# Row scatters issued in pairs behind VectorE's products, and a new order of the units

## The edit

Each pair of scatters but a chunk's first now waits on the chip for one VectorE product (`qk` or `pv`), the last one that the plan sees done when that pair begins. In the plan, a pair may begin only 3.0 us (`LAG`) after the end of the pair before. The urgencies and windows are other numbers, and so all engines may run their units in another order. No unit is added or taken away, and buffers and transfers stay as they are.

```diff
     def planned():
-        URG = {... ('sp', 'zero'): 3.9, ('dve', 'values'): -0.4, ('dve', 'sum'): 2.0, ('dve', 'mix'): -0.6,
-               ('pool', 'inv1'): 4.9, ('pool', 'inv2'): 2.9, ('pool', 'scatter'): 1.2, ('pool', 'gather'): 3.6,
-               ('act', 'exp'): 4.9, ('act', 'again'): 5.4, ('act', 'sil'): 4.8, ('act', 'yr'): -0.6, ('pe', 'sums'): 2.6,
-               ('pe', 'turn'): 3.6, ('pe', 'upR'): 4.5, ('pe', 'upS'): 6.4, ('pe', 'down'): 2.8}
-        AHEAD = {... 'inv2': 0.4, 'scatter': 1.5, 'turn': 0.2, 'back': 0.8, 'sums': 0}
+        URG = {... ('sp', 'zero'): 6.7, ('dve', 'values'): 2.0, ('dve', 'sum'): 2.5, ('dve', 'mix'): 1.6,
+               ('pool', 'inv1'): 6.1, ('pool', 'inv2'): 1.5, ('pool', 'scatter'): 3.4, ('pool', 'gather'): 1.9,
+               ('act', 'exp'): 3.9, ('act', 'again'): 3.6, ('act', 'sil'): 3.3, ('act', 'yr'): -1.5, ('pe', 'sums'): 4.4,
+               ('pe', 'turn'): 6.0, ('pe', 'upR'): 7.3, ('pe', 'upS'): 2.5, ('pe', 'down'): 0.6}
+        AHEAD = {... 'inv2': 0.8, 'scatter': 0.8, 'turn': 0.8, 'back': 3.0, 'sums': 1.5, 'xo': 0.2, 'tab': 0}
         HOP = .15
+        LAG = 3.0
...
                 put("pool", "scatter", ("scatter", c, q), (1.0 if q == 0 else 0) + 1.45 * QUAD,
-                    waits(("pos", c), ("share", c), ("ln2c", c, n // 2 - 1)))
+                    waits(("pos", c), ("share", c), ("ln2c", c, n // 2 - 1)) + ([(("scatter", c, q - 1), LAG)] if q else []))
...
-        return order, seq
-
-    ORDER, SEQ = planned()
+
+        products = sorted((end, key) for key, end in ends.items() if key[0] in ("qk", "pv") and key[2] < NH)
+        paced = {}
+        for c in range(CHUNKS):
+            for q in range(1, K * TILE[c] // QUAD):
+                at = ends["scatter", c, q] - 1.45 * QUAD - HOP
+                past = [key for end, key in products if end <= at]
+                if past:
+                    paced[c, q] = past[-1]
+        return order, seq, paced
+
+    ORDER, SEQ, PACED = planned()
...
                     nc.gpsimd.tensor_tensor(scatter_pause[:], zero[:, 0:1], zero[:, 1:2], ALU.add)\
                         .then_inc(s["scatter_pause"], 1)
+                if (c, q) in PACED:
+
+                    of, m, g = PACED[c, q]
+                    pool.wait_ge(s[of], NH * m + g + 1)
                 for m in range(QUAD * q, QUAD * (q + 1)):
```

More of the change, by code:

```diff
@@ L95, in planned @@
     def planned():
[L96 to L102, removed]
-              ('pe', 'turn'): 3.6, ('pe', 'upR'): 4.5, ('pe', 'upS'): 6.4, ('pe', 'down'): 2.8}
-        AHEAD = {'tr': 0.8, 'sil': 0.4, 'eo': 0, 'upR': 3.0, 'inv2': 0.4, 'scatter': 1.5, 'down': 0, 'upS': 0.2,
-                'scores': 0, 'gather': 0, 'block': 0, 'chain': 0.4, 'turn': 0.2, 'post': 3.0, 'back': 0.8, 'exp': 0,
-                'ln1b': 0.4, 'sums': 0, 'inv1': 0.8, 'sum': 0.4}
+        URG = {('sp', 'load'): 1.6, ('sp', 'result'): 3.3, ('sp', 'block'): 0.3, ('sp', 'zero'): 6.7,
+              ('sp', 'back'): 0.5, ('dve', 'ln1a'): 5.8, ('dve', 'scores'): 4.1, ('dve', 'values'): 2.0,
+              ('dve', 'sum'): 2.5, ('dve', 'chain'): 2.3, ('dve', 'eo'): -1.0, ('dve', 'xo'): -0.4,
+              ('dve', 'mix'): 1.6, ('dve', 'tab'): 6.5, ('pool', 'inv1'): 6.1, ('pool', 'inv2'): 1.5,
+              ('pool', 'scatter'): 3.4, ('pool', 'post'): 6.1, ('pool', 'gather'): 1.9, ('act', 'ln1b'): 1.3,
+              ('act', 'exp'): 3.9, ('act', 'chain'): 2.9, ('act', 'again'): 3.6, ('act', 'sil'): 3.3,
+              ('act', 'xrT'): 2.6, ('act', 'yr'): -1.5, ('pe', 'sums'): 4.4, ('pe', 'chain'): 1.6,
+              ('pe', 'turn'): 6.0, ('pe', 'upR'): 7.3, ('pe', 'upS'): 2.5, ('pe', 'down'): 0.6}
+        AHEAD = {'tr': 0.8, 'sil': 0.4, 'eo': 0, 'upR': 3.0, 'inv2': 0.8, 'scatter': 0.8, 'down': 0, 'upS': 0.2,
+                'scores': 0, 'gather': 0, 'block': 0, 'chain': 0.4, 'turn': 0.8, 'post': 3.0, 'back': 3.0, 'exp': 0,
+                'ln1b': 0.4, 'sums': 1.5, 'inv1': 0.8, 'sum': 0.4, 'xo': 0.2, 'tab': 0}
         HOP = .15
+        LAG = 3.0
         def diagonal(c, g):
```

## The program it belongs to

```python
x = x + tanh(g_xattn[0]) * attention(layernorm(x), ctx, ctx)   # softmax over 16 x 16 heads of a token
# feed-forward part, xf = layernorm(x), D = 128, H = 256, E = 8, K = 2
shared_out = (silu(xf @ sw1) * (xf @ sw3)) @ sw2
logits = xf @ router_w.T + experts_bias
rw, sel = top_k(logits, K)
rw = softmax(rw)
cw = (one_hot(sel, E) * rw[..., None]).sum(axis=1)
moe_out = einsum('te,teh,ehd->td', cw, silu(xf @ w1) * (xf @ w3), w2)
x = x + tanh(g_ffn[0]) * (moe_out + shared_out)
```

## Where the time went without the edit

| what | value |
|---|---|
| median of 3 runs | 657.74 us |
| the profiled execution: time, span | 659.49 us, 657.3 us |
| TensorE busy | 465.4 us (71%) |
| VectorE busy | 529.1 us (80%) |
| ScalarE busy | 253.1 us (39%) |
| GpSimd busy | 358.8 us (55%) |
| row scatters (`rows_in`), GpSimd | 128, 136.8 us busy |
| result posts (`ybuf`), GpSimd | 149, 164.9 us busy |
| chain that ended last: VectorE, TensorE, SyncE's queue, DMA, GpSimd | 45%, 14%, 13%, 7%, 5% |
| moved by DMA, mean rate | 93.30 MB, 142 GB/s |

### One profiled run, no edit

How to read it: one execution, slowest core, us unless ns; L and a number is a source line. 1 busy time by engine, 2 the same in 40 slices (tenths; PEclk the granted TensorE clock), 3 DMA queues, 4 the chain that set the end, 5 groups by cost and what they waited for, 6 DMA issues and landing times.

```text
span 657.3 us, 11405 instructions
## 1 busy us (share of the span) xinstructions
PE 465.4 (71%) x3058; PEld 396.3 (60%) x3058; DVE 529.1 (80%) x1296; ACT 253.1 (39%) x588; POOL 358.8 (55%) x363
## 2 busy tenths in 40 slices
PE   0046074619995989487979895979598889788762
PEld 0035044506883788266957883669468878678751
DVE  6997998999999989999889999978999965111231
ACT  1213214222743173427542652264417533244420
POOL 3012301550578457845777478767874777545551
PEclk9987595959897989699979997979989999899975
DMA  7310101134613651278616613895286246677894
GB/s 243 102 64 12 41 5 64 34 100 133 209 42 102 185 189 46 65 210 251 197 36 179 225 34 72 224 298 154 61 232 191 72 135 192 192 215 225 222 265 159
DMA packets 67980, 93.30 MB, mean 142 GB/s; under 512 B 11160, under 2 KB 38952, under 8 KB 67920
## 3 DMA queue, kind: packets, MB, share of 16 engines
q1 hardware_dynamic: 57040, 69.88, 35.9%
q0 software_dynamic: 10592, 22.70, 12.3%
q10 hardware_dynamic: 288, 0.00, 0.0%
HBM read 69.30 MB, written 26.71 MB: 146 GB/s over the span
## 4 chain that ended last, share of the span: by engine, by line
DVE 45%; PE 14%; SPq 13%; issue 10%; DMA 7%; POOL 5%; ACT 4%; POOLq 0%; DVEq 0%; ACTq 0%
DVE sc L681 7%; DVE prod L676 7%; DVE pv L708 7%; DVE eo L832 5%; SPq L469 4%; SPq L472 3%; SPq L481 3%; DVE stats L646 3%; DMA xr<-rows_in 3%; PE ps_g L1038 2%; ACT xn L888 2%; DMA pv<-ybuf 2%; POOL rows_in L598 2%; PE ps_o L975 2%; PE ps_o L990 2%
## 5 line engine op out<-in xcount | busy, mean ns | idle before, releaser
L606 POOL DMA_INDIRECT ybuf<-yr,xr x149 | 164.9, 1107 | 118.0 <-ACT yr L940 71.5
L598 POOL DMA_INDIRECT rows_in<-xn,idx x128 | 136.8, 1069 | 39.6 <-issue 37.9
L1038 PE MATMUL ps_g<-xrT,wq 128*128 128x128 f32 x1192 | 149.7, 280 | 1.1 <-ACT xrT L932 1.1
L1066 PE MATMUL ps_y<-w2s,eo 128*128 (+1 forms) x852 | 123.9, 291 | 32.4 <-DVE eo L832 17.2
L1038 PEld LDWEIGHTS ps_g<-xrT,wq 128*128 128x128 f32 x1192 | 144.4, 198 | 2.0 <-ACT xrT L932 2.0
L1066 PEld LDWEIGHTS ps_y<-w2s,eo 128*128 128x128 f32 x852 | 111.4, 202 | 41.8 <-issue 22.8
L832 DVE TENSOR_TENSOR eo<-sil,ps_g 128x512 f32<-128x512 f32 (+1 forms) x108 | 72.0, 673 | 65.5 <-ACT sil L925 65.2
L925 ACT ACTIVATE sil<-ps_g 128x512 f32<-128x512 f32 (+1 forms) x108 | 63.7, 592 | 129.9 <-PE ps_g L1038 72.7
L975 PE MATMUL ps_o<-pv,ident 128*128 128x256 f32 (+5 forms) x72 | 34.6, 572 | 84.3 <-DVE pv L716 84.1
L676 DVE TENSOR_TENSOR prod<-xn,ct 128x512 f32<-128x512 f32 (+21 forms) x144 | 93.3, 651 | 1.1 <-issue 1.1
L681 DVE TENSOR_REDUCE sc<-prod 128x64 f32<-128x512 f32 (+21 forms) x144 | 92.4, 647 | 0.0
(11 more groups left out here) (94 smaller groups left out, 423.8 us busy)
## 6 DMA issues: line engine op xcount, KB each, us to landing
wq<-wall SPq DMA_DIRECT2D x149, 256.0 KB, 3.0
xr<-rows_in SPq DMA_DIRECT2D x149, 65.0 KB, 2.9
xo<-ybuf POOLq DMA_DIRECT2D x10, 512.0 KB, 7.9
xt<-in_x SPq DMA_DIRECT2D x7, 512.0 KB, 4.8
ct<-in_ctx SPq DMA_DIRECT2D x7, 512.0 KB, 5.7
out<-xo SPq DMA_DIRECT2D x7, 512.0 KB, 4.6
ybuf<-yr,xr POOLq DMA_INDIRECT x149
wall<-in_L_ffn_w SPq DMA_DIRECT2D x2, 1024.0 KB, 10.3
```

Of the source, the lines that this page charges most:

```text
L598: pool.indirect_dma_start(rows_in, bass.IndirectOffsetOnAxis(ap=idx[:, c % 2, k, t:t + 1], axis=0), xn2[:, c % XN, k, t], None).then_inc(s ...
L606: pool.indirect_dma_start(ybuf, bass.IndirectOffsetOnAxis(ap=xr_i[:, BLOCK[c, r + a] % XG, D + 1:DW], axis=0), yr[:, i % YR, a], None, bou ...
L1038: last = nc.tensor.matmul(ps_g[n % 2][:, q // HC, q % HC, a * P:(a + 1) * P], wq[:, b % WR, q * P:(q + 1) * P], xrT[:, i % 3, a * P:(a + 1 ...
L1066: last = nc.tensor.matmul(ps_y[:, a * D:(a + 1) * D], eo[:, n % 2, c, a * P:(a + 1) * P], w[:, c * D:(c + 1) * D], start=(c == 0), stop=(c ...
```

## Expected

The prediction took VectorE as the bound until about 547 us, then a tail starting from the seventh full chunk's last scatter. Its sum was 657.7 - 9 + 2 = 650.7 us, predicted as 651 us, range 640 to 667 us.

## On the chip

The edit cost 3.8% of the run time.

| | before | after |
|---|---|---|
| median of 10 runs each | 661.54 us (656.81 to 664.58) | 685.03 us (684.35 to 690.88) |
| ratio, 95% interval | | 1.038 (1.034 to 1.042) |
| span of the profiled execution | 657.3 us | 682.2 us |
| TensorE, VectorE, GpSimd busy | 465.4, 529.1, 358.8 us | 484.5, 529.3, 364.4 us |
| scatters of the seven full chunks, first start to last end | 20.5 to 23.3 us each | 41.2 to 52.3 us each |

The change costs 3.8%, 23.5 us between the medians. VectorE's busy time is the same, so its work is not slower; it is surrounded by more idle time. The places of the last chunk's rows (`idx`, the last step of a chunk before its scatters) are ready at 546.4 us before and at 555.8 after. So 9.4 us of the 24.9 by which the profiled span grew are lost up to there, and 15.5 behind it.

What follows compares the result with a forecast made beforehand.

Steps and rivals of the forecast that it cites:

- What bounds the kernel: Until about 547 us VectorE sets the pace, busy 376.81 of 400 us from 80 to 480; then a tail it does not set.
- A gain of 9 us from VectorE's idle time: From 80 to 480 us: earlier result posts and small powers win a good third of VectorE's 23.2 us idle, 9 us.
- 2 us for the last full chunk: Before the tail: the seventh full chunk's scatters end later; seven gaps make 21 us, but an earlier start leaves 2 us.
- The strongest way to the other side: Half of the 21 us of gaps stays before the tail, the order wins nothing: 668 us; slower by over 1%: 0.28.
- The new order: All engines' replanned order, with scatter pairs spread between other GpSimd work, was counted within the 9 us gain.

## Afterwards

### Why the prediction was wrong

Main cause: loads of a chunk's blocks wait for all of its scatters. Planning the scatters in spaced pairs made a chunk's last scatter end 21 to 36 us later (each full chunk's scatters take 41 to 52 us in place of 20 to 23), and the loads came late with it; SyncE's waits for scatters grew from 20.4 to 45.6 us, one of 32.4 us before the sixth full chunk. The experts' work was then left over, 53 block loads behind 540 us instead of 41, and there SyncE issues one block every 1.66 us without waiting for anything, so each block left over is paid in full. The spreading, in the plan and as waits, is 14.3 of the 23.5 us lost: with the new urgencies and no pacing the kernel took 669.7 us, with both 685.0 us. That split is measured. The way from late scatters to the late end is read from the traces, and pacing was never tried without a new plan for the other engines, so a part of the 14.3 us may be that plan: the place of the blank-row writes in SyncE's queue (eight writes to `rows_in` that need VectorE's counts of a set's last chunk first) is one such part that the traces show, and its price is open. The forecast's sum began from 657.7 us, where ten runs of the kernel before have a median of 661.5; that is 3.8 of the 34 us by which it missed.

- **What bounds the kernel.** The prediction took VectorE as the bound until about 547 us and a tail after it that VectorE does not set. That held: VectorE has the last chunk's places at 546.4 us before and at 555.8 after, and the tail behind them grew from 110.9 to 126.4 us.
- **A gain of 9 us from VectorE's idle time.** This step failed, in sign too. In the five windows from 80 to 480 us VectorE lost 4.4 us of work instead, and the last places came 9.4 us later. The reason given was that result posts and small powers stood behind bursts of scatters. The profile before shows little of it: ScalarE's result copies (`yr`), the ones that a late post would hold up, waited 42.3 of 42.4 us for TensorE. One wait of the kind is there. SyncE's block loads stood from 325 to 345.6 us for a post that came only after the burst of scatters from 314.2 to 337.2 us; SyncE's waits for posts in front of block loads in the kernel before, total us, times and longest:

```profile
SPq L481 <- DMA ybuf<-yr,xr: 21.5, 2, 20.5
```

  In the kernel after this wait is gone, and still no time was won, as SyncE's waits for scatters grew by 25.2 us. In the first full chunk there was no post to put between the spread pairs, and GpSimd idled.
- **2 us for the last full chunk.** This was mis-sized as a delay: its scatters ended 30 us later, at 563.2 instead of 533.1 us. As a cost it came close, by luck: with the last two chunks unpaced those scatters ended 17.8 us earlier, and the kernel still took 682.3 us, 2.7 less; in its trace the next blank-row writes stand in SyncE's queue behind two of that chunk's loads and hold up the rest until 571 us.
- **Only the last chunk was priced.** That is the missing term. The rule that holds loads back until a chunk's last scatter holds for every chunk, and the prediction put what it costs in the chunks before at nothing, without a reason. With the first six chunks alone paced, and the last three free, the kernel took 683.8 us, 14 us more than with none paced. The experts do catch up while VectorE sets the pace: their second matmuls were 52 behind the kernel before at 400 us and 14 at 480 us. But the late sixth full chunk put them 56 behind at 540 us, where nothing is left to hide it.
- **The strongest way to the other side** named 668 us, from half of the last chunk's gaps. The direction was right, and the size too small for the same reason.
- **The new order** was taken as help. By itself it cost 9.2 us (669.7 us without pacing). Its trace shows the router's matmuls of the last full chunk behind an expert unit with late rows, its places 8.9 us later and its first block load 12.9 us later; this was read and not isolated. Yet given pacing the new numbers help: with the old ones and pacing the kernel took 717.3 us.

### What to carry to other kernels

Ask of a transfer that is spread out what waits for its last part: a burst of 21 us that lets a chunk go on can be better than the same work over 45 us, even if the issuing engine looks crowded. Work that runs beside the bounding engine may catch up in the middle, so price lateness where it cannot: count what is left of it when the bound engine ends, and find what paces it there. Here that was SyncE's queue, at 1.66 us a block. Look also at what a late unit meets in a queue of fixed order; here it was writes that wait for the next chunk's counts. Before crediting a gain from earlier posts, look for the wait that it would remove: here it was one of 20.5 us in the middle, and removing it won nothing.

### What the runs showed of the hardware

The late start also made TensorE's work itself longer. The same 3,058 matmuls are 484.5 us busy instead of 465.4, and the mean granted clock is 0.86 instead of 0.88. It is lower where TensorE idled more: from 160 to 240 us it is 0.80 after and 0.91 before, with 358 and 451 matmuls, 60.1 and 66.5 us busy. The 16 router matmuls of the last full chunk take 3.58 us in the kernel after, where TensorE had 4 us without work and then only eight matmuls with gaps between; in the kernel before, right behind other matmuls, they take 1.85. Their rows, and the windows of just these stretches (length, then PE, PEld, DVE, ACT and POOL busy, granted clock, DMA share, GB/s):

```profile
506.76 1.09 PE L999 MATMUL ps_o<-ident,xn 128*128 128x128 f32 x4 [4.07 <-ACT xn L902]
508.30 1.08 PE L999 MATMUL ps_o<-ident,xn 128*128 128x128 f32 x4 [0.45 <-ACT xn L902]
510.12 3.58 PE L1004 MATMUL ps_o<-rwT,xnT 128*128 128x8 f32 x16 [0.73 <-ACT xnT L929]
```

```profile
503.23 1.85 PE L990 MATMUL ps_o<-rwT,xnT 128*128 128x8 f32 x16
```

```profile
510.12:513.70 3.58, 3.58 (x17) 3.58 (x18) 0.00 (x0) 3.02 (x8) 2.61 (x4) 0.50 0.13 42
```

```profile
503.23:505.08 1.85, 1.85 (x19) 1.85 (x18) 1.71 (x4) 1.65 (x5) 0.97 (x1) 1.00 0.77 174
```

The granted clock is 0.50 in the one and 1.00 in the other, the levels of 1.2 and 2.4 GHz, and the time differs by a factor of 1.94. The slow row stands on the chain that ended last. Of the full chunks behind the first, three have these matmuls at 3.58 us in the kernel after and one in the kernel before, the rest at 1.85 to 1.95. So idle TensorE has a price on this chain too, of 1.7 us each time; in the end it is small beside the 23.5 us.

SyncE, whose queue looks idle in a table of busy times, is what paces the end: a block's two loads take 0.33 us each in its rows, but with the address arithmetic between them one block goes out every 1.66 us, with no wait in the way.
